# Eight row-block tiles and stores counted through the batches in the value stage of a four-layer network

## The diff under test

`raw` has eight tiles. The store of a block n, counted through all batches, is issued after the copies (and the load) of strip 2n + 6, counted likewise, where it was strip 2n + 3 or the end of a batch. The stores of the last three blocks follow the last strip. SyncE's program has the batches one after another and no loop. A load is issued where it was, and waits for the store and the statistics of the block that had its tile eight blocks earlier.

```diff
+    def sync_strips(self, sp, before_load, after_strip):
+        for hb in range(LEAD):
+            self.load(sp, 0, hb)
+        for b in range(B):
+            self.sync_batch(sp, b, before_load, None, b == B - 1, after_strip)
+
-    def sync_batch(self, sp, b, before_load, between, last):
+    def sync_batch(self, sp, b, before_load, between, last, after_strip=None):
...
             elif between:
                 between(b, u // 2)
+            if after_strip:
+                after_strip(NSTRIP * b + u)
...
+RAWS = 8
+STORED_AFTER = 6
...
-        rs = RowStream(nc, ph, src, scale, shift, NG, plain=True, raws=4, by_batch=True, slots=4)
+        rs = RowStream(nc, ph, src, scale, shift, NG, plain=True, raws=RAWS, by_batch=True, slots=4)
         sums = [ph.ps(f"sum{k}") for k in range(4)]
-        stored = [ph.sem(f"stored{k}") for k in range(4)]
+        stored = [ph.sem(f"stored{k}") for k in range(RAWS)]
...
-            def store(b, hb):
-                ph.hold(sp, added, 4 + NGB * b + 4 * (hb + 1))
-                d = dst[hb][:, :, :, :, bass.ds(b, 1)].rearrange("wb hp wp c b s -> (wp c) (wb hp) (b s)")
-                sp.dma_start(d, rs.raw[hb % 4][:, :].rearrange("p (k s) -> p k s", s=SUB)).then_inc(stored[hb % 4], 16)
+            def store(n):
+                b, hb = n // NB, n % NB
+                ph.hold(sp, added, 4 + 4 * (n + 1))
+                d = dst[hb][:, :, :, :, b].rearrange("wb hp wp c s -> (wp c) (wb hp) s")
+                sp.dma_start(d, rs.raw[hb % RAWS][:, :].rearrange("p (k s) -> p k s", s=SUB)).then_inc(stored[hb % RAWS], 16)
 
             def before_load(b, hb):
-                if hb >= 2:
-                    ph.hold(sp, stored[(hb - 2) % 4], 16 + 64 * b + 16 * ((hb - 2) // 4) + 16)
-                    ph.hold(sp, measured, NB + NB * b + hb - 1)
-                else:
-                    ph.hold(sp, stored[hb + 2], 16 + 64 * b)
-                    ph.hold(sp, measured, NB + NB * b + hb - 1)
-
-            def store_before(b, hb):
-                if hb >= 1:
-                    store(b, hb - 1)
-
-            rs.sync(sp, before_load, lambda b: store(b, NB - 1), store_before)
-            for k in range(4):
-                sp.wait_ge(stored[k], 16 + 64 * B)
+                n = NB * b + hb + LEAD - RAWS
+                if n >= 0:
+                    ph.hold(sp, stored[n % RAWS], 16 * (n // RAWS) + 16)
+                    ph.hold(sp, measured, n + 1)
+
+            def store_after(strip):
+                n = (strip - STORED_AFTER) // 2
+                if n >= 0 and (strip - STORED_AFTER) % 2 == 0:
+                    store(n)
+
+            rs.sync_strips(sp, before_load, store_after)
+            for strip in range(NSTRIP * B, NSTRIP * B + STORED_AFTER):
+                store_after(strip)
+            for k in range(RAWS):
+                sp.wait_ge(stored[k], 16 * B * NB // RAWS)
```

## The program it belongs to

```python
x = x + _L0_conv_ref(_gn(x), ...)      # layer 0, the value stage ends it
x = x + _L1_conv_ref(_gn(x), ...)      # sweeps down, up, right, left
x = x + _L2_conv_ref(_gn(x), ...)      # the same again
x = x + _L3_conv_ref(_gn(x), ...)      # gated convolution and an 8x8 filter

def _L0_conv_ref(x, qkv_w, dw_w, proj_w, temperature):
    qkv = conv1x1(x, qkv_w)
    qkv = depthwise3x3(qkv, dw_w)
    q, k, v = split(qkv)                          # each 48 x 65536 per batch
    attn = softmax(normalize(q) @ normalize(k).T * temperature)
    return conv1x1(attn @ v, proj_w)
```

## The kernel as it stood

| what | value |
|---|---|
| time, median of 3 runs | 11473.8 us |
| span of the profiled execution | 11476.0 us |
| value stage (2010 to 3195 us): TensorE busy | 977.14 us |
| VectorE / ScalarE / GpSimd busy there | 340.88 / 339.63 / 385.33 us |
| granted clock of TensorE there | 0.95 |
| DMA share, rate there | 0.90, 194 GB/s |
| the same in 2345 to 2595 us, inside a batch | 0.93, 204 GB/s |
| the same in 2300 to 2345 us, over a border of batches | 0.76, 162 GB/s |

### One profiled run, no edit

How to read it: one execution, slowest core, us unless ns; L and a number is a source line. 1 busy time by engine, 2 the same in 40 slices (tenths; PEclk the granted TensorE clock), 3 DMA queues, 4 the chain that set the end, 5 groups by cost and what they waited for, 6 DMA issues and landing times. The chain is left out here.

```text
span 11476.0 us, 229342 instructions
## 1 busy us (share of the span) xinstructions
PE 10327.3 (90%) x76604; PEld 9507.3 (83%) x76604; DVE 7582.3 (66%) x19436; ACT 3280.8 (29%) x3654; POOL 5475.9 (48%) x5025
## 2 busy tenths in 40 slices
PE   0899998788889998999899998999959899998989
PEld 0899998555579998998799998988859899898964
DVE  6444544222268886878778877866668788787854
ACT  0222222322222451024321550056533233222310
POOL 0777774333345554555455554554434454444410
PEclk9999999999999999999999999987779999999999
DMA  8888885999966467779765568789957777776779
GB/s 180 165 160 157 156 154 106 195 198 194 194 155 175 132 175 165 175 164 215 171 165 154 156 165 174 177 183 220 211 114 127 116 123 118 123 124 114 126 216 362
DMA packets 1563267, 1910.07 MB, mean 166 GB/s; under 512 B 843434, under 2 KB 1434128, under 8 KB 1471888
## 3 DMA queue, kind: packets, MB, share of 16 engines
q1 hardware_dynamic: 1562512, 1900.86, 76.5%
HBM read 781.57 MB, written 578.81 MB: 119 GB/s over the span
## 5 line engine op out<-in xcount | busy, mean ns | idle before, releaser
L745 POOL TENSOR_TENSOR rl_wide<-rl_wide,rl_state 96x512 f32<-96x512 f32 x510 | 818.9, 1606 | 770.5 <-ACT rl_state L659 770.5
L277 PE MATMUL du_sum<-du_high,sw_down_high 96*96 96x256 f32 x6132 | 1080.3, 285 | 60.5 <-DVE du_high L339 33.0
L277 PE MATMUL du_sum<-du_low,sw_down_high 96*96 96x256 f32 x6132 | 1114.9, 290 | 0.1
L277 PE MATMUL du_sum<-du_high,sw_down_low 96*96 96x256 f32 x6132 | 1072.3, 283 | 0.0
L1480 PE MATMUL gf_four<-gf_full_high,l_w_hid_full_high 128*128 128x256 f32 x3072 | 894.9, 291 | 114.7 <-DMA gf_left<-gf_full_high 114.7
L1480 PE MATMUL gf_four<-gf_full_low,l_w_hid_full_high 128*128 128x256 f32 x3072 | 883.7, 288 | 79.8 <-DMA gf_left<-gf_full_low 79.7
L944 POOL TENSOR_TENSOR gf_sums<-gf_block 96x520 f32<-96x520 f32 x512 | 602.7, 1207 | 687.3 <-DVE gf_hid_a L1564 680.9
L950 POOL TENSOR_TENSOR gf_full_low<-gf_sums,gf_full_high 96x2080 fp32r<-96x2080 f32 x128 | 595.3, 4651 | 635.7 <-DVE gf_hid_a L1564 630.7
L277 PEld LDWEIGHTS du_sum<-du_high,sw_down_high 96*96 96x96 f32 x6132 | 825.4, 163 | 68.8 <-DVE du_high L339 34.8
L1480 PE MATMUL gf_four<-gf_full_high,l_w_hid_full_low 128*128 128x256 f32 x3072 | 882.3, 287 | 0.0
L1480 PE MATMUL gf_four<-gf_left,l_w_hid_left_twice 128*128 128x256 f32 x3072 | 880.9, 287 | 0.0
(11 more groups left out here) (219 smaller groups left out, 29994.6 us busy)
## 6 DMA issues: line engine op xcount, KB each, us to landing
du_wide<-x SPq DMA_DIRECT2D x32, 3072.0 KB, 17.0
up<-du_wide SPq DMA_DIRECT2D x32, 3072.0 KB, 20.9
rl_wide<-up SPq DMA_DIRECT2D x128, 768.0 KB, 15.9
rl_wide<-x SPq DMA_DIRECT2D x128, 768.0 KB, 16.6
x<-rl_wide SPq DMA_DIRECT2D x128, 768.0 KB, 13.5
down<-du_lines SPq DMA_DIRECT2D x28, 3072.0 KB, 23.8
du_lines<-down SPq DMA_DIRECT2D x28, 3072.0 KB, 16.4
right<-rl_lines SPq DMA_DIRECT2D x28, 3072.0 KB, 23.4
```

The lines of the kernel that those rows point to most:

```text
L277: mm = self.nc.tensor.matmul(self.half_line(r, c), w[0:kk, k, :], x[0:kk, (r - 1) % RING, 2 * c:2 * c + 2, k:k + PAIRS], start=(n == 0 and ...
L745: nc.gpsimd.tensor_tensor(at, at, by_sub_block(row), ALU.add).then_inc(placed, 1)
```

## Expected

A chain around SyncE was taken to pace the value stage, unchanged at 18.4 us a block. Three borders at 9.6 us gave 29 us off, with 2 us allowed for TensorE; forecast 11447 us, between 11415 and 11476.

## On the chip

Run time went down by 0.82%.

The kernel after takes 11383.9 us (median of 4 runs, 11367.19 to 11409.04) against 11475.5 us before (median of 4): a ratio of 0.9918, with the interval 0.9901 to 0.9934. It is 92 us faster, three times the 29 us of the sum.

What follows compares the result with a forecast made beforehand.

Steps and rivals of the forecast that it cites:

- the 29 us of the sum: Value stage: removing SyncE's holds at the three borders between batches takes 3 x 9.6 = 29 us off the end.
- The direction: Whole kernel: faster by over 0.2% with chance 0.56, within 0.2% with 0.33, slower by over 0.2% with 0.11.
- the border: Between batches: SyncE stands 13.38 us in its store; ScalarE's starts are 28.0 us apart, 9.6 more than in the steady part.
- 18.4 us: Steady part of the value stage: the step from one ScalarE start to the next, 2421.16 - 2402.75, taken per block.
- the freed tiles and the later store shorten nothing there: Steady part of the value stage: the change leaves the chain around SyncE, 18.4 us a block, as it is.
- 8.7 us for the load: Chain inside a batch: the load's part of the 18.4 us a block, in a chain the change leaves as it is.
- 2 us for TensorE: Odd strip's copies behind the store: TensorE falls back, may return 1 to 4 us at each border; 2 taken of the whole.
- The way to the other side: Shared queue: each load lands 1 us later, 64 us over 64 blocks, less 29, so 11509 us; chance of slower 0.11.

## Looking back

### Why the prediction was wrong, and by what

**The outcome.** The kernel was 92 us faster, 11384 against 11475 us, because its value stage went from 1178 to 1088 us. The main cause is that a store issued right behind a load keeps the copies of the block's second (odd) strip off that load: the load lands in 6.9 us instead of 7.8 (medians), and blocks inside a batch came 16.67 us apart instead of 17.70, some 58 us over 56 of them. The rest, 32 of the stage's 90 us, is the borders between batches.

**The direction and the border were right.** The prediction took three waits of SyncE at the ends of batches as 9.6 us each, 29 us in all. With a hold for the end of the batch put back into the kernel after, the time rose from 11384 to 11423 us (32 us by the ratios to the kernel before), and the trace shows 9.1 us at each border, 27 us together. This term stands. Its working leaned on one long block: 18.4 us was the step between two starts that were read, where the mean is 17.70. The three steps at the borders of the kernel before (28.0, 29.8 and 28.9 us) are 11.2 us over that mean, 34 us together.

**The step that failed: "the freed tiles and the later store shorten nothing there".** The prediction saw the chain that sets the pace inside a batch: load, normalize, high part, low part, copies, next load. It took its 8.7 us for the load as a constant, since the load is issued at the same point of the order. But the time of a load depends on what is issued right behind it. With each block's store issued four strips after its first, right behind a load, the median load lands in 6.9 us and the kernel takes 11401 us; with the store five strips on, behind the odd strip's copies, it lands in 8.6 us and the kernel takes 11459 us. With the store in its old place, and SyncE held until the load had landed, the load took 6.8 us instead of 8.7. (That kernel took 11558 us all the same, since its store then stood right ahead of the next strip's copies and held them up by 4.2 us in every block.) So the copies behind the load cost it 1.9 us in that form of the program, without a loop over the batches; between the kernels before and after it is 0.9. The 8.7 us that the prediction read were one block too, from the issue to ScalarE's start, where the median is 8.2 before and 7.2 after. The trace of the kernel before had the sign of it: inside a batch the DMA share was 0.93, and SyncE issued nothing for 7.7 us of a block (2417.6 to 2425.4 us), after all six copies of the odd strip had been issued within 4.5 us of the load.

The Trainium skill, in "DMA: Bandwidth & Descriptors", section "Two DMAs through the same engine are not ordered", says that the descriptors of one queue of a DMA engine start in order but are pipelined. That fits what the runs show, a load that is still slowed by what comes after it: if each transfer ended before the next began, holding the copies back would not have taken the landing from 8.7 to 6.8 us. No run here shows what inside the queue does it, nor why 768 KB of store behind the load cost it next to nothing (6.9 us) where 974 KB of copies did.

**The place was seen as a cost.** The prediction counted the store behind the load against the change: 2 us for TensorE, which would get the odd strip's copies later. They do come later, SyncE being held 6.4 us in the issue of the first (median). TensorE did not pay: from 2100 to 3000 us its waits for high copies fell from 107.2 to 14.1 us, and those for low copies rose only from 41.3 to 52.6 us. (26.6 us are new, three waits for the next batch's weights at the borders.) The delayed copies run while ScalarE and GpSimd prepare the next strip, when the queue had room.

**The way to the other side was real but needs another order.** The prediction's strongest case for a slower kernel was a load that shares the queue with a store and lands 1 us later. With the store issued before the load the load landed in 9.9 us, 3 us later, the kernel took 11588 us and blocks were 20.0 us apart, 3.3 us over the kernel after. In the order of the change it is the load that goes first.

**Why the gain ends at 92 us.** A block's load, store and twelve copies are 3.57 MB, which at the 216 GB/s of the kernel after take 16.5 us. With loads issued three blocks ahead ScalarE waited 1 us for its load instead of 11, and the kernel took 11390 us, no less than the kernel after. A second store for each block then added 223 us, 3.5 of the 3.6 us that its bytes take at that rate. So the kernel before was paced by the chain, with room in the queue, and the kernel after by the queue itself, with little left in the chain.

**A loss within the change.** The program without a loop over batches is no gain by itself: put alone into the kernel before, it gave 11505 against 11486 us (ratio 1.0015), with loads landing in 8.8 instead of 7.8 us. That form is 0.25 of the 0.55 us a block that hid the borders' gain when the store was left in its old place (11481 us, ratio 1.0005). In the kernel after no such loss shows: with a loop over the middle batches it took 11405 us (ratio 0.9924, against 0.9918).

**What stays open.** Why a load issued with constants for the batch lands later than one whose address comes from a register, when the bytes are the same (the constants also let SyncE issue the load 0.3 us sooner after ScalarE's start, 9.4 against 9.7 us by the medians); and 0.3 us of the 0.55 us by which blocks got longer with the store in its old place and the borders open. No version beat the kernel after: the nearest, with loads three blocks ahead, is the same within the intervals.

### What to carry to other kernels

Where one queue carries loads that a chain waits for and copies that nobody needs yet, the order within a block can be worth more than a removed wait (58 us against 32 here): try the load first, the bulky transfer without a reader right behind it, and the rest after that. Don't take the landing time in the chain as fixed when the change moves what is issued behind it. Then try one load more ahead, and a transfer that nobody needs: if the first leaves the pace as it is and the second costs its full time, the queue's bytes set the pace, and the place to look is fewer bytes.

### What the runs showed of the hardware

- SyncE was held in the issue of a DMA with a load and a store of 768 KB each right before it: 5.2 to 9.2 us (median 6.4) on the first copy after them in the kernel after, 6.6 to 9.1 us (median 8.3) with loads three blocks ahead; with a store alone right before it, 3.98 us on a load and 4.19 us on a copy. The trace shows it as the duration of the issue and not as a wait.
- A 768 KB load landed in 8.7 us with six copies (974 KB in all) issued right behind it, in 6.8 us when they were held back, and in 6.9 us with a 768 KB store right behind it. With twelve copies issued shortly before it and the store behind it, it landed in 8.7 us.
- The DMA share of this stage passed 1 (1.01 to 1.06, at 210 to 216 GB/s, 2100 to 3000 us) in the kernel after and in the variants with the store right behind the load or with loads three blocks ahead; the stage of the kernel before showed 0.91 and 196 GB/s and was still shortened by 8%.
- A load issued by constants took 0.43 us of SyncE and landed in 8.8 us, one with the batch in a register 0.33 us and 7.8 us, in kernels that differ in nothing but the loop and this form (the stores have it too).
